# Fifteen ticks of attention: four of them in a loop on the engines, or all fifteen written out

## The chip, the cores and the metric

The kernel runs on one core of a Trainium2 chip. The metric is the device time of one execution in microseconds (us), as the median of several runs. TensorE (PE in the profile) multiplies matrices, VectorE (DVE) and ScalarE (ACT) work element by element, GpSimd (POOL) does small arithmetic and issues the scatters, and SyncE (SP) issues most of the other transfers. Each engine has its own stream of instructions. The streams meet only at semaphores: an instruction can wait until a counter has reached a value, and can raise a counter when it is done.

## The reference

128 samples have 48 tokens of 256 numbers each: 16 come from image patches and 32 from a text input. A layer of attention with running sums follows, and then a layer of eight experts, of which each token uses two.

```python
h = _L0_tok_ref(x, L0_tok_W, L0_tok_b, L0_tok_pos_emb)
h = jnp.concatenate([h, txt], axis=1)                 # (128, 48, 256)
h = h + _L0_attn_ref(_layernorm(h), ...)
#   Q = x @ WQ.T, K = x @ WK.T, running sums (cumsum) over the 48 steps of
#   projections of K and of the inverse keys, products with projections of Q,
#   a sum divided by the step's count, and a product with WO
h = h + _L0_ffn_ref(_layernorm(h), ...)
#   gate = x @ W_gate; the two best of 8 experts, softmax over the two;
#   y = relu(x @ W1[e] + b1[e]) @ W2[e] + b2[e], weighted and averaged
```

## The kernel before

The 128 samples lie on the 128 partitions, so a step is one token of every sample. Attention works on groups of four steps (`GS = 4`), and 48 steps make twelve groups (`GROUPS = 12`). It is a pipeline of **ticks**: in tick g every engine does the attention of group g, the second layer norm of group g-1, the choice of experts for group g-2, and the sending of group g-3's rows to the lists of the experts. So there are fifteen ticks, 0 to 14; the first and the last leave out the parts that don't exist. Image tokens are made in the first ticks as well.

Each engine has a function `tick(g, par)`, where `par` is the parity of g and picks one of two buffers. The order in `tick` is the order on that engine; nothing else sorts it:

- POOL: `pool_scatter(g-3)`, eight indirect DMAs (L328) that write rows of 265 numbers to the list of an expert in DRAM, and then `pool_ln2(g-1)`, four small instructions (L304, L305, L307, L309) that turn mean and variance into the factor and the shift of the second layer norm. L307 is a power.
- ACT: `act_meta(g-3)`, which completes the rows, `act_tail(g-2)` (L438), which writes normalised rows by POOL's factor and shift, and copies and scalings for attention.
- PE: projections (L914), `pe_out(g-1)` (L926, L930), `pe_t2(g-2)` (L883), which transposes the rows, `pe_gate(g-2)` (L940) and `pe_rank(g-2)`.
- DVE: running sums, `dve_h2(g-1)`, `dve_stats2(g-1)`, products of attention (L586, L593, L595, L597), the choice (`dve_choose`), the places in the lists (`dve_route(g-2)`, which ends with L659) and the low halves of the factors (L604).

A scatter of group g-3 waits for ACT's rows and for DVE's places of that group; `act_tail(g-2)` waits for POOL's layer norm of the tick before; `pe_t2` waits for ACT's rows; DVE's choice waits for PE's gate. So one group goes round POOL, ACT, PE, DVE and POOL again.

How the ticks are written differs: ticks 0 to 5 are written out, ticks 6 to 9 are two rounds of a loop on the engine whose body is two ticks, and ticks 10 to 14 are written out again. PE, DVE, ACT and POOL each have this loop. In its body g is a register, so addresses within the big tensors (`h_all`, `weights`, `shift`) and the values that a semaphore must reach are worked out on the engine. `FIRST_LOOPED = 6` sets the first looped tick.

```python
for g in range(FIRST_LOOPED):
    tick(g, g % 2)
with pool.Fori(FIRST_LOOPED // 2, GROUPS // 2 - 1) as i:
    tick(2 * i, 0)
    tick(2 * i + 1, 1)
for g in range(GROUPS - 2, GROUPS + 3):
    tick(g, g % 2)
```

After the last scatter `experts` begins: SP reads the first rows back from the lists (L1117), PE transposes them (L1335) and multiplies (L1351, L1366, L1368), in loops over tiles that stay as they are.

Of the kernel before, what the change touches and what calls it, by code (L numbers as in the profile page):

```python
# [39 lines left out]
GROUPS = STEPS // GS  # L40
IMG_GROUPS = T_IMG // GS
FIRST_LOOPED = 6
# [81 lines left out]
def attention(nc, sb_, sems, psum, ps, cst, ident, table, lists, out, out_steps, txt, xp, tok_wt, tok_b, pos,  # L124
              pack_a, pack_qk, pack_b, alphas, w1_v, w2_v, b1t, consts, w1h, w1l, w2hl, raw, w1raw, w2raw,
              b1_s, w_raw, w_high, b1_in, low_w1, low_w2):
    with ExitStack() as st:
# [206 lines left out]
        def _(pool):  # L334
# [26 lines left out]
            def tick(g, par):  # L361
                if not isinstance(g, int) or 3 <= g:
                    pool_scatter(pool, g - 3, 1 - par)
                if not isinstance(g, int) or 1 <= g <= GROUPS:
                    pool_ln2(pool, g - 1, 1 - par)
                if isinstance(g, int) and g < IMG_GROUPS:
# [34 lines left out]
        def act_ln1(act, g, par):  # L401

            i = ln1_set(g) if isinstance(g, int) else len(ln1_sets) - 1
            act.wait_ge(ln_ready[0], ln1_before(i + 1))
            if not isinstance(g, int) or g >= 1:
# [13 lines left out]
        def act_query(act, g, n, bank, dst, scaled, used):  # L420

            act.wait_ge(proj_done, 4 * g + n)
            if not isinstance(g, int) or g >= 1:
                act.wait_ge(used, g)
# [6 lines left out]
        def act_tail(act, g, par):  # L431

            act.wait_ge(ln_ready[1], g + 1)
            if not isinstance(g, int) or g >= 2:
                act.wait_ge(scattered[par], 64 * (g - par))
# [5 lines left out]
        def act_meta(act, g, par):  # L441

            if not isinstance(g, int) or g >= 2:
                act.wait_ge(scattered[par], 64 * (g - par))
# [5 lines left out]
        def act_exp(act, g):  # L450

            act.wait_ge(gsub_ready, g + 1)
            if not isinstance(g, int) or g >= 1:
                act.wait_ge(exs_ready, g)
            nc.scalar.activation(ex[:], gsub[:], ACT.Exp).then_inc(ex_ready, 1)

        def act_factors(act, g):

            act.wait_ge(factors_ready, 2 * g + 2)
            if not isinstance(g, int) or g >= 1:  # L460
# [3 lines left out]
        def act_x2t(act, g):  # L464

            if not isinstance(g, int) or g >= 1:
# [7 lines left out]
        def _(act):  # L474
# [12 lines left out]
            def tick(g, par):  # L487
                if not isinstance(g, int) or 3 <= g:
                    act_meta(act, g - 3, 1 - par)
                if not isinstance(g, int) or 2 <= g <= GROUPS + 1:  # L490
                    act_tail(act, g - 2, par)
                if not isinstance(g, int) or g < GROUPS:
                    act_query(act, g, 3, bank_p[2], q1_s, q1_scaled, q1_used)
                if isinstance(g, int) and g + 1 < IMG_GROUPS:
                    act_ln1(act, g + 1, 1 - par)
                if isinstance(g, int) and g == 0:
                    act_tok(act, 2, 0)
                    act_query(act, g, 4, bank_p[0], q2_s, q2_scaled, q2_used)
                if not isinstance(g, int) or 2 <= g <= GROUPS + 1:
                    act_x2t(act, g - 2)  # L500
                if not isinstance(g, int) or g + 1 < GROUPS:
                    act_xt(act, g + 1)
                if not isinstance(g, int) or 1 <= g < GROUPS:
                    act_query(act, g, 4, bank_p[0], q2_s, q2_scaled, q2_used)
                if not isinstance(g, int) or 2 <= g <= GROUPS + 1:
                    act_exp(act, g - 2)
                if isinstance(g, int) and g + 2 < IMG_GROUPS:
# [6 lines left out]
                if not isinstance(g, int) or IMG_GROUPS <= g + 2 < GROUPS:  # L514
                    act_ln1(act, g + 2, par)
                if not isinstance(g, int) or IMG_GROUPS - 2 <= g < GROUPS:
                    act_factors(act, g)

            for g in range(FIRST_LOOPED):
                tick(g, g % 2)  # L520
            with act.Fori(FIRST_LOOPED // 2, GROUPS // 2 - 1) as i:
                tick(2 * i, 0)
                tick(2 * i + 1, 1)
            for g in range(GROUPS - 2, GROUPS + 3):
# [55 lines left out]
        def dve_forward(dve, g):  # L580
# [3 lines left out]
            if not isinstance(g, int) or g >= 1:  # L584
# [14 lines left out]
        def dve_low_factors(dve, g):  # L599

            dve.wait_ge(f_high, g + 1)
            if not isinstance(g, int) or g >= 1:
# [3 lines left out]
        def dve_choose(dve, g, par):  # L606
# [11 lines left out]
            if not isinstance(g, int) or g >= 1:  # L618
# [4 lines left out]
        def dve_route(dve, g, par):  # L623
# [30 lines left out]
            if not isinstance(g, int) or g >= 2:  # L654
# [8 lines left out]
        def _(dve):  # L663
# [60 lines left out]
            def tick(g, par):  # L724
                if not isinstance(g, int) or g < GROUPS:
                    dve_keys(dve, g)
                if not isinstance(g, int) or 1 <= g <= GROUPS:
                    dve_h2(dve, g - 1)
                if not isinstance(g, int) or g < GROUPS:
                    dve_forward(dve, g)  # L730
                if isinstance(g, int) and g == 0:
# [3 lines left out]
                if not isinstance(g, int) or 1 <= g <= GROUPS:  # L735
                    dve_stats2(dve, g - 1, 1 - par)
                if not isinstance(g, int) or g + 1 < GROUPS:
                    dve_xt(dve, g + 1)
                if not isinstance(g, int) or 2 <= g <= GROUPS + 1:
                    dve_choose(dve, g - 2, par)  # L740
                if not isinstance(g, int) or 1 <= g < GROUPS:
                    dve_inverse(dve, g)
                if not isinstance(g, int) or 2 <= g <= GROUPS + 1:
                    dve_route(dve, g - 2, par)
                if not isinstance(g, int) or g < GROUPS:
                    dve_low_factors(dve, g)
                if isinstance(g, int) and g < IMG_GROUPS:
# [5 lines left out]
            for g in range(FIRST_LOOPED):  # L753
                tick(g, g % 2)
            with dve.Fori(FIRST_LOOPED // 2, GROUPS // 2 - 1) as i:
                tick(2 * i, 0)
                tick(2 * i + 1, 1)
            for g in range(GROUPS - 2, GROUPS + 3):
# [95 lines left out]
        def pe_t1(pe, g):  # L854

            for k in range(2):
                pe.wait_ge(xn_ready, GS * g + 2 * k + 2)
                if isinstance(g, int) and g == 0:
                    pe.wait_ge(h_sum, k + 1)
                if isinstance(g, int) and g in (1, 2):  # L860
                    pe.wait_ge(xtl_ready, 2 * (g - 1) + k + 1)
                if not isinstance(g, int) or g >= 3:
# [7 lines left out]
        def pe_t2(pe, g, par):  # L870

            for k in range(2):
                pe.wait_ge(x2_ready, GS * g + 2 * k + 2)
                if isinstance(g, int) and g == 0:
                    pe.wait_ge(h_sum, 2 * IMG_GROUPS)
                    pe.wait_ge(xtl_ready, 6)
                elif not isinstance(g, int) or g + 2 < GROUPS:
# [9 lines left out]
        def pe_keys1(pe, g):  # L887

            if not isinstance(g, int) or g >= 1:
# [3 lines left out]
        def pe_query1(pe, g):  # L893

            if not isinstance(g, int) or g >= 1:
# [22 lines left out]
        def pe_out(pe, g):  # L918

            pe.wait_ge(f_low, g + 1)  # L920
            if isinstance(g, int) and g == 0:
                pe.wait_ge(h_sum, 6)
            for k in range(2):
                if not isinstance(g, int) or g >= 1:
# [8 lines left out]
        def pe_gate(pe, g):  # L933
            pe.wait_ge(x2t_ready, 2 * g + 2)
            if not isinstance(g, int) or g >= 1:
# [8 lines left out]
        def pe_rank(pe, g, par):  # L944

            pe.wait_ge(sel_ready, g + 1)
            if not isinstance(g, int) or g >= 1:
# [11 lines left out]
        def _(pe):  # L959
# [40 lines left out]
            def tick(g, par):  # L1000
                if not isinstance(g, int) or g < GROUPS:
                    pe_keys1(pe, g)
                    pe_query1(pe, g)
                if isinstance(g, int) and g == 0:
                    pe_tok(pe, 2, 0)
                if not isinstance(g, int) or 1 <= g <= GROUPS:
                    pe_out(pe, g - 1)
                if not isinstance(g, int) or 2 <= g <= GROUPS + 1:
                    pe_t2(pe, g - 2, par)
                if not isinstance(g, int) or g < GROUPS:  # L1010
                    pe_query2(pe, g)
                if not isinstance(g, int) or g + 1 < GROUPS:
                    pe_t1(pe, g + 1)
                if isinstance(g, int) and g <= 1:
                    pe_tok(pe, 2 + g, 1 - g)
                if not isinstance(g, int) or 2 <= g <= GROUPS + 1:
                    pe_gate(pe, g - 2)
                if not isinstance(g, int) or g + 1 < GROUPS:
                    pe_keys2(pe, g + 1)
                if not isinstance(g, int) or 2 <= g <= GROUPS + 1:  # L1020
                    pe_rank(pe, g - 2, par)
                if isinstance(g, int) and g == 1:
                    pe_tok(pe, 3, 1)

            for g in range(FIRST_LOOPED):
                tick(g, g % 2)
            with pe.Fori(FIRST_LOOPED // 2, GROUPS // 2 - 1) as i:
                tick(2 * i, 0)
                tick(2 * i + 1, 1)
            for g in range(GROUPS - 2, GROUPS + 3):  # L1030
# [393 lines left out]
```

## Time and profile before

| | |
|---|---|
| median of 3 runs | 893.46 us (892.71 to 893.82) |
| the profiled execution's own time | 895.49 us |
| its span, first to last instruction | 893.5 us |
| busy: PE | 830.5 us (93%) |
| busy: DVE, POOL, ACT | 564.9, 386.0, 383.7 us |
| PE's granted clock, mean | 0.959 |

The profiled execution takes 2.03 us more than the median, and 1.99 us of it lie outside the span. Attention fills the first 260 us or so; the experts fill the rest, where PE is almost always busy. Starts are counted from the first instruction of the span. In a row of the timeline the bracket at the end is the time that the engine sat idle before the instruction, and the arrow what ended it; "issue" is idle time in which the engine waited for nothing that the profile shows.

### The profile page before, as it was taken

The page shows a single profiled execution, that of the slowest core. Times are in us where ns is not written, and L with a number is a line of the kernel's source. Part 1 is how long each engine was busy: PE and PEld are TensorE (multiplying, and loading weights), DVE is VectorE, ACT ScalarE, POOL GpSimd, SP SyncE. Part 2 cuts the span into 40 slices and gives each one's busy share as a digit, 9 for nine tenths or more (in the row PEclk, how much of TensorE's full clock was granted, in tenths as well). Part 3 has the DMA queues.
Part 4 walks back from the last instruction along what each step waited for, and adds up shares of the span by engine and source line. Part 5 has one row for each costly group of instructions (what it writes and reads, how often), then busy time and mean ns, then how long its engine had stood idle before and what let it go on. Part 6 is the DMA issues. An engine that isn't in the chain of part 4 may idle for free. (4 is left out here: it accounts for less than half of the span.)

```text
span 893.5 us, 19863 instructions
## 1 busy us (share of the span) xinstructions
PE 830.5 (93%) x5484; PEld 748.5 (84%) x5485; DVE 564.9 (63%) x1330; ACT 383.7 (43%) x929; POOL 386.0 (43%) x464
## 2 busy tenths in 40 slices
PE   8999999998507999999999999999999999999995
PEld 6777877776407999999999999999999999999994
DVE  0774888877325655855775585567557757755553
ACT  0234777664214435343533454353435344344431
POOL 1231477777742233633543354336235334533333
PEclk9999999998557999999999999999999999999998
DMA  8612232332363253343325213522533533222222
GB/s 329 258 50 83 91 130 101 135 121 105 116 183 142 36 142 49 49 111 79 48 48 142 47 25 55 140 46 45 136 53 48 118 72 49 48 45 41 43 46 32
DMA packets 52343, 81.19 MB, mean 91 GB/s; under 512 B 5360, under 2 KB 43472, under 8 KB 51920
## 3 DMA queue, kind: packets, MB, share of 16 engines
q1 hardware_dynamic: 31264, 52.87, 17.9%
q0 software_dynamic: 19584, 26.67, 17.9%
q10 hardware_dynamic: 1456, 1.19, 0.5%
q8 instruction: 17, 0.28, 0.1%
q14 instruction: 22, 0.18, 0.1%
HBM read 45.33 MB, written 35.38 MB: 90 GB/s over the span
## 5 line engine op out<-in xcount | busy, mean ns | idle before, releaser
L1366 PE MATMUL bank<-w2hl,hh 128*128 128x512 f32 x800 | 284.7, 398 | 3.7 <-DVE y L1303 3.5
L1191 POOL DMA_INDIRECT out<-y,meta_i x104 | 168.3, 1618 | 262.6 <-DVE y L1310 240.5
L1351 PE MATMUL bank<-xh,w1h 128*128 128x256 f32 (+1 forms) x832 | 235.8, 283 | 6.4 <-issue 4.8
L1351 PE MATMUL bank<-xl,w1h 128*128 128x256 f32 (+1 forms) x832 | 236.8, 285 | 0.0
L1351 PE MATMUL bank<-xh,w1l 128*128 128x256 f32 (+1 forms) x832 | 236.2, 284 | 0.0
L1242 ACT ACTIVATE hid<-bank,b_s 128x256 f32<-128x256 f32 (+1 forms) x416 | 170.7, 463 | 139.4 <-PE bank L1351 129.4
L1368 PE MATMUL bank<-w2hl,hl 128*128 128x256 f32 x800 | 223.8, 280 | 0.0
L1366 PEld LDWEIGHTS bank<-w2hl,hh 128*128 128x128 f32 x800 | 150.4, 188 | 36.7 <-issue 2.8
L1351 PEld LDWEIGHTS bank<-xh,w1h 128*128 128x128 f32 x832 | 159.9, 192 | 10.1 <-issue 8.2
L1274 DVE TENSOR_TENSOR xl<-bank,xh 128x512 fp32r<-128x512 f32 x53 | 36.6, 691 | 196.7 <-ACT xh L1223 196.2
L1351 PEld LDWEIGHTS bank<-xh,w1l 128*128 128x128 f32 x832 | 158.8, 191 | 0.0
L1351 PEld LDWEIGHTS bank<-xl,w1h 128*128 128x128 f32 x832 | 158.5, 191 | 0.0
L1294 DVE TENSOR_TENSOR hl<-hid,hh 128x512 fp32r<-128x512 f32 (+1 forms) x208 | 148.4, 714 | 7.1
L1368 PEld LDWEIGHTS bank<-w2hl,hl 128*128 128x128 f32 x800 | 150.4, 188 | 0.0
L1292 DVE CAST hh<-hid 128x512 fp32r<-128x512 f32 (+1 forms) x208 | 104.6, 503 | 30.5 <-PE bank L1368 27.0
L328 POOL DMA_INDIRECT expert_lists<-rows,dest x96 | 99.4, 1036 | 40.2 <-issue 25.6
L1255 ACT ACTIVATE y<-bank,meta_w 128x256 f32<-128x256 f32 x100 | 42.3, 472 | 159.6 <-PE bank L1368 159.3
L1172 POOL CAST meta_i<-meta_w 128x2 int32<-128x2 f32 x53 | 15.1, 285 | 93.5 <-DMA out<-y,meta_i 93.5
L1335 PE MATMUL bank<-cst,xe 128*128 128x128 f32 x212 | 32.4, 276 | 24.0 <-DMA xe<-expert_lists 24.0
L1303 DVE SCALAR_TENSOR_TENSOR y<-bank,meta_w,y 128x256 f32<-128x256 f32 x100 | 43.7, 476 | 5.6 <-ACT y L1255 5.6
L1335 PEld LDWEIGHTS bank<-cst,xe 128*128 128x128 f32 x212 | 24.7, 141 | 24.3 <-DMA xe<-expert_lists 24.3
L1310 DVE SCALAR_TENSOR_TENSOR y<-b_s,meta_w,y 128x256 f32<-128x256 f32 x100 | 43.7, 477 | 1.1 <-DVE y L1303 1.1
(151 smaller groups left out, 1036.6 us busy)
## 6 DMA issues: line engine op xcount, KB each, us to landing
raw<-in_w SPq DMA_DIRECT2D x16, 1024.0 KB, 7.1
xe<-expert_lists SPq DMA_DIRECT2D x53, 265.0 KB, 2.8
out<-h_all SPq DMA_DIRECT2D x12, 512.0 KB, 2.6
h_all<-in_txt SPq DMA_DIRECT2D x2, 2048.0 KB, 17.7
px<-in_xp SPq DMA_DIRECT2D x5, 768.0 KB, 11.5
out<-y,meta_i POOLq DMA_INDIRECT x104, 3.8
raw<-in_xp SPq DMA_DIRECT2D x2, 768.0 KB, 13.6
expert_lists<-rows,dest POOLq DMA_INDIRECT x96, 2.7
```

What stands on the lines that cost most here:

```text
L328: nc.gpsimd.indirect_dma_start(out=lists, out_offset=bass.IndirectOffsetOnAxis(ap=dest[par][:, j, c:c + 1], axis=0), in_=rows[par][:, j, : ...
L1191: nc.gpsimd.indirect_dma_start(out=out, out_offset=bass.IndirectOffsetOnAxis(ap=meta_i[:, s:s + 1], axis=0), in_=y[:, s, :], in_offset=Non ...
L1242: nc.scalar.activation(hid[:, c, 0:n], bank_s[c // 2][:, TILE * (c % 2):TILE * (c % 2) + n], ACT.Relu, bias=b1_s[:, ds(e * HC + c, 1)]).th ...
L1255: nc.scalar.activation(y1[:, s, :], bank_y[s][:, D:2 * D], ACT.Copy, scale=meta_w[:, s, ds(1 + e, 1)]).then_inc(y1_ready, SUB // subs)
L1292: nc.vector.tensor_copy(hh[:, v, 0:n], hid[:, v, 0:n]).then_inc(hh_ready, 1)
L1294: nc.vector.tensor_tensor(hl[:, v, 0:n], hid[:, v, 0:n], hh[:, v, 0:n].bitcast(F32), ALU.subtract).then_inc(hl_ready, 1)
L1303: nc.vector.scalar_tensor_tensor(y2[:, s, :], bank_y[s][:, 0:D], w, y1[:, s, :], ALU.mult, ALU.add).then_inc(y2_ready, SUB // subs)
L1310: nc.vector.scalar_tensor_tensor(y[:, s, :], b2_s[:, ds(e, 1), :].squeeze(1), w, y2[:, s, :], ALU.mult, ALU.add).then_inc(y_ready, SUB // ...
L1335: last = nc.tensor.transpose(bank_x[:, TILE * c + P * s:TILE * c + P * s + P], xe[:, s, P * c:P * c + P], ident)
L1351: last = nc.tensor.matmul(bank_s[c // 2][:, TILE * (c % 2):TILE * (c % 2) + n], w[:, d, P * c:P * c + P], x[:, d, 0:n], start=(d == 0 and ...
L1366: nc.tensor.matmul(bank_y[s][:], hh[:, c, P * s:P * s + P], w2hl[k][:, c, :], start=(c == 0), stop=False)
L1368: last = nc.tensor.matmul(bank_y[s][:, 0:D], hl[:, c, P * s:P * s + P], w2hl[k][:, c, 0:D], start=False, stop=(c == HC - 1))
```

## The change

In all four engines' programs the three loops over ticks become one Python loop over all fifteen, so that ticks 6 to 9 are written out as the others are. `FIRST_LOOPED` goes. With g always a number, the tests `not isinstance(g, int) or ...` shrink to the comparison behind them; for ticks 6 to 9 they choose the same work in the same order as the loop's body did. In the loop `act_ln1` waited for all sets of the first layer norm, and now for the set of its own group, which is one of the last two. SP's loop over the twelve stores of `h_all`, and all loops of the experts, stay. The core of the diff, for POOL (ACT, DVE and PE have the same edits):

```diff
-FIRST_LOOPED = 6
...
             def tick(g, par):
-                if not isinstance(g, int) or 3 <= g:
+                if 3 <= g:
                     pool_scatter(pool, g - 3, 1 - par)
-                if not isinstance(g, int) or 1 <= g <= GROUPS:
+                if 1 <= g <= GROUPS:
                     pool_ln2(pool, g - 1, 1 - par)
...
-            for g in range(FIRST_LOOPED):
-                tick(g, g % 2)
-            with pool.Fori(FIRST_LOOPED // 2, GROUPS // 2 - 1) as i:
-                tick(2 * i, 0)
-                tick(2 * i + 1, 1)
-            for g in range(GROUPS - 2, GROUPS + 3):
+            for g in range(GROUPS + 3):
                 tick(g, g % 2)
...
-            i = ln1_set(g) if isinstance(g, int) else len(ln1_sets) - 1
+            i = ln1_set(g)
             act.wait_ge(ln_ready[0], ln1_before(i + 1))
```

Two places show what stands in an engine's program. On POOL before, from the end of tick 5 into tick 6, the first of the loop's body (`ISA` and `REGISTER_ALU` are instructions on registers or waits on their values, `x8` counts alike rows):

```order
L309 TENSOR_TENSOR shift<-nmean_0,rstd 128x4
L372 UNCONDITIONAL_BRANCH
L372 ISA
L323 ISA
L324 REGISTER_ALU
L328 DMA expert_lists<-rows,dest 51200x265 x8
L303 REGISTER_ALU
L304 TENSOR_TENSOR veps_1<-mv_1,eps 128x4
L305 TENSOR_SCALAR nmean_1<-mv_1 128x4
L306 ISA
L307 ISA
L307 TENSOR_TENSOR rstd<-veps_1,rsq 128x4
```

The same place on POOL now:

```order
L308 TENSOR_TENSOR shift<-nmean_0,rstd 128x4
L327 DMA expert_lists<-rows,dest 51200x265 x8
L303 TENSOR_TENSOR veps_1<-mv_1,eps 128x4
L304 TENSOR_SCALAR nmean_1<-mv_1 128x4
L306 TENSOR_TENSOR rstd<-veps_1,rsq 128x4
```

The scatters and the layer norm's instructions are the same and in the same order; the branch and the register instructions are gone (line numbers are one lower).

On DVE before, the end of the places of a group in the loop's first tick (`dest` holds the places, `f_l` is L604's result):

```order
L637 ISA
L637 TENSOR_TENSOR seldest<-place,sel 128x32
L639 TENSOR_SCALAR rev<-place 128x32
L642 RECIPROCAL exinv<-exsum 128x4
L644 TENSOR_TENSOR rev<-rev,sel 128x32
L646 ISA
L646 TENSOR_REDUCE last<-seldest 128x4
L648 REGISTER_ALU
L648 SCALAR_TENSOR_TENSOR weights<-exs,exinv 128x32
L652 TENSOR_REDUCE revmax<-rev 128x4
L656 TENSOR_SCALAR dest<-last 128x4
L658 REGISTER_ALU
```

The same place on DVE now:

```order
L626 TENSOR_TENSOR seldest<-place,sel 128x32
L628 TENSOR_SCALAR rev<-place 128x32
L631 RECIPROCAL exinv<-exsum 128x4
L633 TENSOR_TENSOR rev<-rev,sel 128x32
L635 TENSOR_REDUCE last<-seldest 128x4
L637 SCALAR_TENSOR_TENSOR weights<-exs,exinv 128x32
L641 TENSOR_REDUCE revmax<-rev 128x4
L645 TENSOR_SCALAR dest<-last 128x4
```

Here too only the register instructions between them are gone.

## Rows read from the trace of the kernel before

**Rows 1.** Timeline of POOL, first scatters, ticks 4 to 11: start, us, instruction, idle.

```profile
114.39 1.08 POOL L328 DMA_INDIRECT expert_lists<-rows,dest  x1 [0.70 <-ACT rows L438]
...
127.14 1.08 POOL L328 DMA_INDIRECT expert_lists<-rows,dest  x1 [0.70 <-ACT rows L438]
...
140.14 1.08 POOL L328 DMA_INDIRECT expert_lists<-rows,dest  x1 [1.02 <-ACT rows L438]
...
153.56 1.08 POOL L328 DMA_INDIRECT expert_lists<-rows,dest  x1 [0.84 <-ACT rows L438]
...
167.44 1.08 POOL L328 DMA_INDIRECT expert_lists<-rows,dest  x1 [1.16 <-ACT rows L438]
...
181.23 1.08 POOL L328 DMA_INDIRECT expert_lists<-rows,dest  x1 [0.83 <-ACT rows L438]
...
195.02 1.08 POOL L328 DMA_INDIRECT expert_lists<-rows,dest  x1 [0.34 <-issue]
...
208.06 1.08 POOL L328 DMA_INDIRECT expert_lists<-rows,dest  x1 [0.70 <-ACT rows L438]
```

**Rows 2.** Timeline of POOL: first and last layer norm instruction, ticks 5 and 6.

```profile
137.22 0.23 POOL L304 TENSOR_TENSOR veps<-mv,eps 128x4 f32<-128x4 f32 x1
...
138.91 0.21 POOL L309 TENSOR_TENSOR shift<-nmean,rstd 128x4 f32<-128x4 f32 x1
...
150.72 0.22 POOL L304 TENSOR_TENSOR veps<-mv,eps 128x4 f32<-128x4 f32 x1
...
152.53 0.20 POOL L309 TENSOR_TENSOR shift<-nmean,rstd 128x4 f32 x1 [0.17 <-POOL rstd L307]
```

**Rows 3.** Timelines of ACT and DVE: rows behind POOL's shift, and the last place.

```profile
126.47 2.08 ACT L438 ACTIVATE rows<-h_all,shift,rstd 128x256 f32<-128x256 f32 x4 [0.72 <-POOL shift L309]
...
138.31 0.16 DVE L659 TENSOR_SCALAR dest<-revmax 128x4 int32<-128x4 f32 x1
```

**Rows 4.** Timeline of PE: `pe_out`'s first matmul, ticks 5, 6, 8, 9 and 10.

```profile
126.43 0.50 PE L926 MATMUL bank<-g_bias,ones 33*128 33x512 f32 x1 [0.24 <-DVE f_l L604]
...
139.20 0.49 PE L926 MATMUL bank<-g_bias,ones 33*128 33x512 f32 x1 [0.27 <-DVE f_l L604]
...
165.90 0.49 PE L926 MATMUL bank<-g_bias,ones 33*128 33x512 f32 x1 [0.69 <-DVE f_l L604]
...
181.77 0.49 PE L926 MATMUL bank<-g_bias,ones 33*128 33x512 f32 x1
...
194.68 0.50 PE L926 MATMUL bank<-g_bias,ones 33*128 33x512 f32 x1 [0.40 <-DVE f_l L604]
```

**Rows 5.** Timelines of POOL and SP: first scatter of tick 14, experts' first load.

```profile
245.58 0.97 POOL L328 DMA_INDIRECT expert_lists<-rows,dest  x1 [1.43 <-DVE dest L659]
...
264.18 0.39 SPq L1117 DMA_DIRECT2D xe<-expert_lists  x1
```

**Rows 6.** Windows: stretch, its us, POOL busy (instructions), PE's clock, DMA share, GB/s.

```profile
127.14:140.14 13.00, 9.67 (x12) 1.00 0.33 124
140.14:195.02 54.88, 41.73 (x48) 0.94 0.32 118
195.02:234.12 39.10, 30.06 (x36) 0.80 0.34 125
```

**Rows 7.** Timelines of POOL and DVE: a scatter beside L586 in ticks 5 and 6.

```profile
129.81 0.97 POOL L328 DMA_INDIRECT expert_lists<-rows,dest  x1 [0.30 <-issue]
...
129.80 0.73 DVE L586 TENSOR_TENSOR factors<-q_s,c 128x512 f32<-128x512 f32 x1
...
142.80 1.47 POOL L328 DMA_INDIRECT expert_lists<-rows,dest  x1 [0.30 <-issue]
...
142.74 0.69 DVE L586 TENSOR_TENSOR factors<-q_s,c 128x512 f32<-128x512 f32 x1
```

**Rows 8.** Windows: PE busy and its granted clock in tick 8.

```profile
167.44:181.23 13.79, 13.51 (x67) 0.75 0.32 117
```

**Rows 9.** Timeline of PE: the first matmul of the experts' second tile.

```profile
280.98 0.58 PE L1351 MATMUL bank<-xh,w1h 128*128 128x256 f32 x1 [2.79 <-issue]
```

More of the change, by code:

```diff
@@ L422, in act_query @@
             act.wait_ge(proj_done, 4 * g + n)
-            if not isinstance(g, int) or g >= 1:
+            if g >= 1:
                 act.wait_ge(used, g)
@@ L452, in act_exp @@
             act.wait_ge(gsub_ready, g + 1)
-            if not isinstance(g, int) or g >= 1:
+            if g >= 1:
                 act.wait_ge(exs_ready, g)
@@ L464, in act_x2t @@
         def act_x2t(act, g):
-            if not isinstance(g, int) or g >= 1:
+            if g >= 1:
                 act.wait_ge(gate_done, g)
@@ L513, in tick @@
                         act_tok(act, 3, 1)
-                if not isinstance(g, int) or IMG_GROUPS <= g + 2 < GROUPS:
+                if IMG_GROUPS <= g + 2 < GROUPS:
                     act_ln1(act, g + 2, par)
-                if not isinstance(g, int) or IMG_GROUPS - 2 <= g < GROUPS:
+                if IMG_GROUPS - 2 <= g < GROUPS:
                     act_factors(act, g)
[L519 to L524, printed above, removed]
+            for g in range(GROUPS + 3):
                 tick(g, g % 2)
@@ L583, in dve_forward @@
             dve.wait_ge(c_sum, GS * g + GS + 1)
-            if not isinstance(g, int) or g >= 1:
+            if g >= 1:
                 dve.wait_ge(f_high, g)
@@ L601, in dve_low_factors @@
             dve.wait_ge(f_high, g + 1)
-            if not isinstance(g, int) or g >= 1:
+            if g >= 1:
                 dve.wait_ge(out_done, 2 * g)
@@ L751, in tick @@
                         dve_stats1(dve, i)
[L753 to L758, printed above, removed]
+            for g in range(GROUPS + 3):
                 tick(g, g % 2)
@@ L873, in pe_t2 @@
                 pe.wait_ge(x2_ready, GS * g + 2 * k + 2)
-                if isinstance(g, int) and g == 0:
+                if g == 0:
                     pe.wait_ge(h_sum, 2 * IMG_GROUPS)
                     pe.wait_ge(xtl_ready, 6)
-                elif not isinstance(g, int) or g + 2 < GROUPS:
+                elif g + 2 < GROUPS:
                     pe.wait_ge(xtl_ready, 2 * (g + 2) + k + 1)
@@ L887, in pe_keys1 @@
         def pe_keys1(pe, g):
-            if not isinstance(g, int) or g >= 1:
+            if g >= 1:
                 pe.wait_ge(q2_scaled, GS * g)
@@ L893, in pe_query1 @@
         def pe_query1(pe, g):
-            if not isinstance(g, int) or g >= 1:
+            if g >= 1:
                 pe.wait_ge(q1_scaled, GS * g)
@@ L920, in pe_out @@
             pe.wait_ge(f_low, g + 1)
-            if isinstance(g, int) and g == 0:
+            if g == 0:
                 pe.wait_ge(h_sum, 6)
             for k in range(2):
-                if not isinstance(g, int) or g >= 1:
+                if g >= 1:
                     pe.wait_ge(h2_ready, 2 * (g - 1) + k + 1)
@@ L934, in pe_gate @@
             pe.wait_ge(x2t_ready, 2 * g + 2)
-            if not isinstance(g, int) or g >= 1:
+            if g >= 1:
                 pe.wait_ge(gate_copied, g)
@@ L946, in pe_rank @@
             pe.wait_ge(sel_ready, g + 1)
-            if not isinstance(g, int) or g >= 1:
+            if g >= 1:
                 pe.wait_ge(carry_ready, g + 1)
```

91 lines of the change are left out of this document (43 added, 48 removed).

## The prediction

> **What bounds the kernel now.** I read the page's slices first, to find where attention ends, then the timeline of POOL through ticks 4 to 14, and then the timelines of DVE, ACT and PE beside it. Only attention changes, so the question is which engine sets the pace of a tick there.
>
> It is POOL. Its first scatter of a tick starts at 114.39, 127.14, 140.14, 153.56, 167.44, 181.23, 195.02 and 208.06 [rows 1]. The reader is to see two things in these rows. First, the idle time ahead of them is the same 0.70 us in written-out ticks that lie far apart (4, 5 and 11), although the profile names ACT's rows as releaser; rows that this scatter needs were written a tick earlier, and the last place was done at 138.31 + 0.16 = 138.47 while POOL's layer norm ran on to 138.91 + 0.21 = 139.12 [rows 2, 3]. So the 0.70 us is what POOL needs to begin, not a wait, and POOL never waits for another engine until tick 14. Second, ACT is the one that waits: `act_tail` starts at 126.47 after 0.72 us idle for POOL's shift [rows 3]. PE is nearly as tight, with 0.24 and 0.27 us idle for DVE in a tick [rows 4].
>
> The delay reaches the end undiminished. POOL's layer norm of tick 12 releases ACT's last rows, these release PE's gate and DVE's places, and tick 14's first scatter waits 1.43 us for those, at 245.58; seven more follow, and SP's load that opens the experts is issued at 264.18 [rows 5]. The experts' loops are the same in both kernels. A microsecond won by POOL before tick 12 is thus a microsecond of the whole time, as long as DVE's places don't come late.
>
> **The change part by part.** A written-out tick in its clean form takes POOL 127.14 - 114.39 = 12.75 us. From tick 5's first scatter to tick 10's are 195.02 - 127.14 = 67.88 us [rows 1], for five ticks: tick 5, which is written out but ends in the entry to the loop, and the four looped ones. Five clean ticks would be 63.75 us. So 4.13 us lie here, and they fall into two parts.
>
> *Part A, the loop itself.* The gaps ahead of the first scatter are 1.02 (entry), 0.84, 1.16 (the jump back), 0.83 and 0.34 (exit), where a written-out tick has 0.70 [rows 1]: 0.32 + 0.14 + 0.46 + 0.13 - 0.36 = 0.69 us. The layer norm takes 152.53 + 0.20 - 150.72 = 2.01 us with its waits on registers, against 139.12 - 137.22 = 1.90 us without [rows 2]: 0.11 us, four times, 0.44 us. Together 1.13 us. All of it lies on POOL's path and goes with the register instructions.
>
> *Part B, longer instructions.* POOL is busy 41.73 us in the four looped ticks, against 9.67 us in tick 5 [rows 6]: 41.73 - 4 x 9.67 = 3.05 us. The same twelve instructions run in each, so they were held up. Two pairs of rows show by what [rows 7]. In tick 6 a scatter starts at 142.80, 0.06 us into DVE's L586 (142.74 to 143.43), and takes 1.47 us instead of 0.97; in tick 5 the same scatter starts at 129.81, 0.01 us after L586, and takes 0.97. POOL is held when it starts inside a DVE instruction that reads both inputs from SBUF, until about its end; DVE has five long ones in a tick (L586, L593, L595, L597, L604). The Trainium skill says so too (SBUF — State Buffer, Who interferes with whom): a DVE instruction with two SBUF inputs and a GpSimd one that reads SBUF exclude each other, and the one issued second blocks fully. By that rule the scatter at 129.81 would have been held as well, and each written-out tick would pay for it: 0.6 us, as an estimate, or 2.4 us in four ticks and a time of 891.7. The row shows no hold, so the sum goes by the row.
>
> What of part B goes is a question of phase, not of the loop. Tick 5 has none. In the three written-out ticks 10 to 12 POOL is busy 30.06 - 3 x 9.67 = 1.05 us longer [rows 6]. With ticks 4 and 5 clean that is 1.05 / 5 = 0.21 us a tick, and I let the four ticks keep 4 x 0.21 = 0.84 us. So 3.05 - 0.84 = 2.21 us go. The bounds are 0 (the phase stays as bad as in the loop) and 3.05 plus the 1.05 of ticks 10 to 12, whose phase changes too. I choose nearer to the written-out rows, since DVE's own register instructions, which spread its work in the loop, go as well.
>
> *The other engines.* ACT, DVE and PE lose their branches and register instructions. They wait for POOL, so that saves nothing by itself; it keeps their places ahead of POOL. What is late next is DVE's place: it is there 0.65 us before POOL asks (138.47 against 139.12), and the round of PE and DVE, from one `pe_out` to the next, is 139.20 - 126.43 = 12.77 us in written-out form [rows 4], a hair longer than POOL's 12.75. So a tick can't fall below about 12.75 us, and the sum doesn't assume it. The wait of `act_ln1` on its own set instead of all sets costs nothing: POOL's program has those layer norms done by tick 1.
>
> *Sum.* 1.13 + 2.21 = 3.34 us less. Against the profiled execution: 895.49 - 3.34 = 892.15 us; against the median of the runs, which is 2.03 us lower, 893.46 - 3.34 = **890.1 us**.
>
> **The rivals.** *The collisions stay.* DVE and POOL meet as badly in written-out ticks 6 to 9 as in the loop, and only part A goes: 893.46 - 1.13 = 892.3 us. For it: 129.81 misses L586 by a hundredth of a microsecond [rows 7], so a tick needs little to slip into a hold, and tick 10, which is written out, took 208.06 - 195.02 = 13.04 us. Against it: two clean ticks in a row.
>
> *PE and DVE become the bound through the clock.* In tick 8 PE's granted clock is 0.75 on average [rows 8], a mix of its two levels (2.4 and 1.2 GHz), after ticks in which PE idled more (0.69 us ahead of 165.90). The round then took 181.77 - 165.90 = 15.87 us, and POOL's slow ticks hid it. If the clock falls again, the round needs 3 x 12.77 + 15.87 = 54.18 us for the four ticks, where it took 194.68 - 139.20 = 55.48 [rows 4]. PE gains 1.3 us, and POOL, which has 0.65 us in hand before it waits for a place, 1.95: 891.5 us. For it: the dip is in this profile. Against it: PE idles only some 0.25 us in a written-out tick [rows 4], and the clock is 1.00 in tick 5 [rows 6].
>
> *Slower: the longer code isn't there in time.* Written-out ticks 8 and 9 are code that must be brought in, where the loop's second round ran what was there. The nearest price is a wait for nothing that the profile shows: 2.79 us on PE where the experts begin a new tile [rows 9]. One such stall in each of ticks 6 to 9, on an engine of the round, is 4 x 2.79 = 11.2 us: 893.46 - 3.34 + 11.2 = 901.3 us. It decides from the second stall on (2 x 2.79 = 5.6 against 3.34). Against it: ticks 3 to 5 and 10 to 12 are the same code written out, and POOL's gap is 0.70 there all the same [rows 1]. The Trainium skill is against it as well (Runtime: NRT & Kernel Launch, Instruction fetch mechanics): prefetch is sequential, and it is a taken branch that breaks it; by that the loop pays and straight code doesn't, and the jump back cost POOL 1.16 - 0.83 = 0.33 us here, which part A holds already.
>
> That the change doesn't do what it says is shut out by the order of the instructions: branch and register instructions are gone, and nothing else has moved.
>
> **How the numbers follow.** I give the forecast (890.1) 0.56, staying collisions (892.3) 0.21, the clock rival (891.5) 0.14, stalls on code (901.3) 0.06, and 0.03 to a slip of the clock at the experts' start that I can't place. A difference of 0.2% is 1.79 us, about what a measurement of this kernel can tell from no change; so faster means below 891.67. Nearly all of the forecast lies there, a bit over half of the clock rival and a fifth of the collisions: 0.54 + 0.08 + 0.04 = 0.66. Slower is the stalls and part of the rest, 0.07. The same: 0.27. The range's low end is all of parts A and B gone with the 1.05 us of ticks 10 to 12: 893.46 - 1.13 - 3.05 - 1.05 = 888.2; its high end takes in the rival of the collisions with the 0.4 us that single runs lie above their median: 892.7.
>
> **What would show it.** Right: POOL's first scatters of ticks 6 to 10 lie 12.75 to 13.0 us apart, with 0.70 us idle ahead of each; the layer norm takes 1.9 us everywhere; POOL's busy time in ticks 6 to 9 is 39 to 40 us; SP's first load starts some 3.3 us earlier, and the experts take as long as before. Part B wrong: scatters of about 1.4 us in ticks 6 to 9 beside L586, L593 or L595. The clock rival: a stretch at half clock in these ticks, and POOL idle for more than 0.70 us with DVE's place as releaser. Stalls: idle time ended by "issue" on PE, DVE or ACT in ticks 6 to 9. The whole is wrong if attention ends 3 us earlier and the time doesn't follow.

## The result and the profile after

The changed kernel is slower. Its median is 899.71 us (898.61 to 900.29) against 893.64 us for the kernel before, measured beside it: a ratio of 1.0067, 95% interval [1.005, 1.0085], or 6.07 us more. The forecast was 890.1 us. The profiled execution of the changed kernel took 898.61 us with a span of 896.1 us; the kernel before had 893.5 us, so the two traces differ by 2.6 us. That is less than the medians do, because the trace of before is of one of its longer executions and that of the changed kernel of its shortest. (The section on the profile before puts 1.99 of the 2.03 us over the median outside the span. But 1.9 to 2.0 us lie outside in every execution of that kernel recorded beside the experiments, so the 2.03 us lie within.) The changed kernel has 2.5 to 2.9 us outside. Line numbers of the experts are 21 lower than before, and those of POOL's scatters one lower.

Attention became shorter, as the prediction said. The timeline of POOL in the changed kernel, first scatters of ticks 5 to 10, 13 and 14 with one layer norm (start, us, instruction, idle ahead of it):

```profile
127.15 1.08 POOL L327 DMA_INDIRECT expert_lists<-rows,dest  x1 [0.70 <-ACT rows L432]
...
139.93 1.08 POOL L327 DMA_INDIRECT expert_lists<-rows,dest  x1 [0.70 <-ACT rows L432]
...
150.08 0.24 POOL L303 TENSOR_TENSOR veps<-mv,eps 128x4 f32<-128x4 f32 x1
...
151.79 0.21 POOL L308 TENSOR_TENSOR shift<-nmean,rstd 128x4 f32<-128x4 f32 x1
152.70 1.08 POOL L327 DMA_INDIRECT expert_lists<-rows,dest  x1 [0.69 <-ACT rows L432]
...
165.41 1.08 POOL L327 DMA_INDIRECT expert_lists<-rows,dest  x1 [0.69 <-issue]
...
178.19 1.08 POOL L327 DMA_INDIRECT expert_lists<-rows,dest  x1 [0.71 <-ACT rows L432]
...
190.89 1.08 POOL L327 DMA_INDIRECT expert_lists<-rows,dest  x1 [0.69 <-ACT rows L432]
...
230.41 1.08 POOL L327 DMA_INDIRECT expert_lists<-rows,dest  x1 [1.39 <-ACT rows L432]
...
241.44 0.97 POOL L327 DMA_INDIRECT expert_lists<-rows,dest  x1 [1.00 <-DVE dest L648]
```

Ticks 6 to 9 now take 12.70 to 12.78 us, where they took up to 13.88 [rows 1]; the layer norm takes 151.79 + 0.21 - 150.08 = 1.92 us [rows 2]. The windows of POOL's busy time (the fifth pair of numbers) over the same two stretches as in [rows 6]:

```profile
127.15:139.93 12.78, 12.53 (x77) 10.13 (x77) 11.39 (x43) 9.28 (x25) 9.77 (x13) 1.00 0.34 127
139.93:190.89 50.96, 50.03 (x302) 40.48 (x302) 45.44 (x169) 37.08 (x97) 38.97 (x49) 1.00 0.35 128
```

38.97 us in four ticks, 2.76 less than the 41.73 of before. Part of that is the one trace of before: three more kernels with looped ticks follow below (e2, e9, e11), and there the same 48 instructions take 39.86, 40.47 and 40.85 us. SP's load that opens the experts is issued 4.22 us earlier than in [rows 5], as SP's timeline shows, and behind it PE's with the first transpose of the experts:

```profile
259.96 0.39 SPq L1096 DMA_DIRECT2D xe<-expert_lists  x1
```

```profile
262.83 1.12 PE L1314 MATMUL bank<-cst,xe 128*128 128x128 f32 x4 [23.76 <-DMA xe<-expert_lists]
```

The loss is behind this. From PE's first transpose (262.83) to the end of the span are 896.1 - 262.83 = 633.3 us; in the kernel before that transpose starts at 267.01, and 893.5 - 267.01 = 626.5 us are left. So the experts, whose code is the same, take 6.8 us more. PE's transposes open each of the 53 tiles, and their starts give every tile's length. Two tiles hold the loss, the seventeenth and the thirty-first. PE's timeline in the changed kernel, transposes of the seventeenth tile and the next, and of the thirty-first and the next:

```profile
444.45 0.60 PE L1314 MATMUL bank<-cst,xe 128*128 128x128 f32 x4
447.77 0.79 PE L1345 MATMUL bank<-w2hl,hh 128*128 128x512 f32 x1 [2.72 <-DVE y L1282]
...
460.72 0.60 PE L1314 MATMUL bank<-cst,xe 128*128 128x128 f32 x4
...
612.15 0.60 PE L1314 MATMUL bank<-cst,xe 128*128 128x128 f32 x4
615.23 0.79 PE L1345 MATMUL bank<-w2hl,hh 128*128 128x512 f32 x1 [2.48 <-DVE y L1282]
...
628.08 0.38 PE L1314 MATMUL bank<-cst,xe 128*128 128x128 f32 x2
```

and in the kernel before:

```profile
449.75 0.60 PE L1335 MATMUL bank<-cst,xe 128*128 128x128 f32 x4
...
450.68 0.50 PE L1366 MATMUL bank<-w2hl,hh 128*128 128x512 f32 x1 [0.32 <-DVE y L1303]
...
462.09 0.60 PE L1335 MATMUL bank<-cst,xe 128*128 128x128 f32 x4
...
612.88 0.60 PE L1335 MATMUL bank<-cst,xe 128*128 128x128 f32 x4
...
625.34 0.60 PE L1335 MATMUL bank<-cst,xe 128*128 128x128 f32 x4
```

460.72 - 444.45 = 16.27 us against 12.34: 3.93 more. The thirty-first tile loses 3.47 in the same way, 15.93 us against 12.46. The other tiles differ by 0.5 us at most, but for the second, which is 1.67 us shorter: PE's granted clock is at half there for 6.8 us in the trace of before (0.50 from 280.30 to 287.10) and for 3.4 us in the changed kernel's (0.50 from 277.00 to 280.40). PE waits for DVE's `y`, so the reason is on DVE. Its timeline in the changed kernel at both places:

```profile
431.61 2.29 DVE L110 TENSOR_TENSOR w1l<-raw,w1h 128x2048 fp32r<-128x2048 f32 x1
437.50 0.69 DVE L1253 TENSOR_TENSOR xl<-bank,xh 128x512 fp32r<-128x512 f32 x1 [3.59 <-issue]
438.10 4.83 DVE L1271 CAST hh<-hid 128x512 fp32r<-128x512 f32 x1
...
446.16 0.69 DVE L1273 TENSOR_TENSOR hl<-hid,hh 128x512 fp32r<-128x512 f32 x1
...
605.37 0.69 DVE L1253 TENSOR_TENSOR xl<-bank,xh 128x512 fp32r<-128x512 f32 x1 [3.85 <-issue]
```

and in the kernel before at the first of them:

```profile
437.37 2.29 DVE L111 TENSOR_TENSOR w1l<-raw,w1h 128x2048 fp32r<-128x2048 f32 x1
440.39 0.69 DVE L1274 TENSOR_TENSOR xl<-bank,xh 128x512 fp32r<-128x512 f32 x1 [0.73 <-ACT xh L1223]
441.00 0.42 DVE L1292 CAST hh<-hid 128x512 fp32r<-128x512 f32 x1
...
444.31 4.72 DVE L1292 CAST hh<-hid 128x512 fp32r<-128x512 f32 x1
449.07 0.69 DVE L1294 TENSOR_TENSOR hl<-hid,hh 128x512 fp32r<-128x512 f32 x1
```

After the split of the first weights (`w1l`), DVE now stands still for 3.59 us with nothing that the profile shows to wait for. The split is the last work in the body of the loop over pairs of experts (`pairs_of_experts`, three rounds, so two jumps back), and the next instruction is the first of the next round. Before, `xl` waited 0.73 us for ACT there. The long CAST beside POOL's split of the second weights is in both (4.83 and 4.72 us); from the start of `w1l` to the last `hl` are 446.16 + 0.69 - 431.61 = 15.24 us against 449.07 + 0.69 - 437.37 = 12.39. PE then idles 2.72 us instead of 0.32, and its granted clock falls. The windows of the changed kernel behind the two waits, where the number after the five pairs is the clock (it is 1.00 from 450.6 to 454.0 in the kernel before):

```profile
447.70:451.10 3.40, 3.33 (x10) 2.85 (x11) 1.64 (x4) 0.66 (x2) 1.89 (x2) 0.50 0.03 2
...
615.00:618.40 3.40, 3.17 (x10) 2.69 (x11) 1.64 (x5) 0.82 (x2) 1.73 (x2) 0.51 0.00 0
```

3.4 us at half clock (1.2 GHz) are 1.7 us of lost work, as an estimate; with 2.72 - 0.32 = 2.40 us of idle time that is 4.1 us, close to the 3.93 measured. What DVE stands still for can be seen in the DMA queues. Of the queue that carries instructions (packets, MB, share), in the 16 us from 424 to 440 of the changed kernel and in the 16 us from 430 to 446 of the kernel before:

```profile
q14 instruction: 5, 0.04, 0.8%
```

```profile
q14 instruction: 1, 0.01, 0.1%
```

Over the whole span that queue moves 33 packets (0.27 MB, 8.2 KB each) in the changed kernel and 22 (0.18 MB) in the one before.

### The profile page after: what moved, and what is told of

Its sections match the earlier page's. It is cut to its first block and busy times, and to the rows that moved or that the text cites. A ratio compares the mean times of both kernels' runs of the same rounds, so it can differ in the third digit from the quotient of the medians.

```text
span 896.1 us, 19605 instructions
## 1 busy us (share of the span) xinstructions
PE 831.1 (93%) x5484; PEld 749.3 (84%) x5485; DVE 562.4 (63%) x1330; ACT 383.0 (43%) x929; POOL 381.2 (43%) x464
## 5 line engine op out<-in xcount | busy, mean ns | idle before, releaser
L1273 DVE TENSOR_TENSOR hl<-hid,hh 128x512 fp32r<-128x512 f32 (+1 forms) x208 | 152.6, 734 | 7.1
L1271 DVE CAST hh<-hid 128x512 fp32r<-128x512 f32 (+1 forms) x208 | 99.4, 478 | 33.7 <-PE bank L1347 30.4
```

Of the source, the lines that this page charges most:

```text
L1271: nc.vector.tensor_copy(hh[:, v, 0:n], hid[:, v, 0:n]).then_inc(hh_ready, 1)
L1273: nc.vector.tensor_tensor(hl[:, v, 0:n], hid[:, v, 0:n], hh[:, v, 0:n].bitcast(F32), ALU.subtract).then_inc(hl_ready, 1)
```

## The experiments

My theory after the comparison: DVE's jump back in the loop over pairs of experts fetches its code anew, and whether it must depends on where that loop stands in DVE's program. Written-out ticks make DVE's program ahead of it 64 instructions longer, as the kernel lists them; in the compiled programs the shifts of the kernels whose other engines are written out are up to 7 smaller (57 for the changed kernel), which alters no reading below. Rivals: written-out ticks as such bring the wait, on DVE or on another engine; or a loop that begins earlier meets another phase of the transfers. To move the loop without touching the work, instructions that only raise an unused counter stand at a place where DVE waits 22 us for PE anyway. The table holds all runs. Shift is how many instructions the loop stands further on in DVE's program than in the kernel before; jump waits are the idle times ended by "issue" ahead of `xl`; packets are those of q14; start is PE's first transpose, and experts is the span less that start. Each ratio is to the kernel before as measured beside that kernel (medians of 893.64 to 894.34), and start, experts, waits and packets are of one profiled execution each.

| kernel | ticks written out on | shift | jump waits | packets | start | experts | median | ratio [95%] |
|---|---|---|---|---|---|---|---|---|
| before | none | 0 | none | 22 | 267.01 | 626.5 | 893.64 | 1 |
| after | all four | 64 | 7.4 us | 33 | 262.83 | 633.3 | 899.71 | 1.0067 [1.005, 1.0085] |
| e1 | all four | 128 | none | 23 | 262.80 | 625.0 | 891.63 | 0.997 [0.9958, 0.9982] |
| e2 | none | 64 | 7.0 us | 33 | 265.83 | 633.5 | 902.74 | 1.01 [1.0071, 1.0128] |
| e3 | POOL, ACT, PE | 0 | none | 22 | 262.71 | 626.7 | 891.98 | 0.997 [0.9956, 0.9984] |
| e4 | DVE | 64 | 7.6 us | 33 | 268.49 | 635.8 | 903.71 | 1.0097 [1.0077, 1.0116] |
| e5 | all four | 96 | none | 23 | 263.07 | 626.0 | 889.85 | 0.9956 [0.9941, 0.997] |
| e6 | all four | 160 | 7.5 us | 34 | 262.19 | 633.1 | 899.26 | 1.0062 [1.0042, 1.0082] |
| e7 | POOL | 0 | none | 22 | 264.23 | 624.9 | 890.71 | 0.9958 [0.9943, 0.9973] |
| e8 | all four | no loop on DVE | 0.3 us | 28 | 262.68 | 626.1 | 891.06 | 0.9961 [0.9946, 0.9976] |
| e9 | none | 32 | 6.3 us | 33 | 265.82 | 632.5 | 902.96 | 1.0102 [1.0085, 1.0119] |
| e10 | all four | 192 | 7.5 us | 34 | 263.37 | 635.1 | 899.59 | 1.0055 [1.0038, 1.0072] |
| e11 | none | 128 | none | 23 | 265.61 | 624.5 | 893.59 | 0.9997 [0.9987, 1.0007] |

### The wait without the change, and the change without the wait

e1 is the changed kernel, and e2 the kernel before, each with 64 counter instructions on DVE:

```diff
             nc.vector.memset(c12[:, :, GS - 1, :], 0.0).then_inc(c_sum, 1)
+            for _ in range(64):
+                dve.sem_inc(dve_waited, 1)
             dve.wait_ge(alpha_in, 16)
```

> All engines' ticks written out, as in the change, and 64 instructions that only raise a counter nobody waits for put at the start of VectorE's program, where it waits 22 us for TensorE anyway. VectorE's later code lies 128 instructions further on than in the kernel before, instead of 64. Theory (place of VectorE's code): the experts lose time because VectorE's code for them lies 64 instructions further on, and at the two jumps back of the loop over pairs of experts it waits some 3.6 us each for its next instructions. If what counts is the place within a stretch of 128 instructions, both waits go: 4 to 5 us faster than the kernel before, about 889. Rival (clock): the two half-clock stretches in the experts came by themselves; nothing changes, about 899.7. Rival (length of code): more code is worse; 899 to 903.

> The kernel before, with its loops over ticks, and the same 64 counter instructions at the start of VectorE's program, so that its later code lies where the change puts it. Theory (place of VectorE's code): the two waits of some 3.6 us for instructions at the jumps back come without the change: 6 to 8 us slower than the kernel before, about 900.5. Rivals (clock, or length of the written-out code on all engines): as the kernel before, within 1 us of 893.6.

The places changed sides: the changed kernel lost its waits and became faster than the kernel before (0.997); the kernel before, whose ticks are still looped, got them and became 1% slower. The waits of DVE in e2 (total, times, longest):

```profile
DVE xl L1276 <- issue: 7.0, 2, 3.5
```

So the wait is not a matter of written-out ticks, nor of when the experts begin. (e11 below begins them at 265.61, beside e2's 265.83, and has none.) The experts of e2 take 633.5 us instead of 626.5, and its tile behind the first jump back is as much longer as the changed kernel's (3.99 us against 3.93).

### One engine at a time

e3 writes the ticks out on POOL, ACT and PE and leaves DVE's loop; e4 writes them out on DVE alone; e7 on POOL alone. For the engines named, each has this edit (e3 three times, e4 and e7 once):

```diff
-            for g in range(FIRST_LOOPED):
-                tick(g, g % 2)
-            with pool.Fori(FIRST_LOOPED // 2, GROUPS // 2 - 1) as i:
-                tick(2 * i, 0)
-                tick(2 * i + 1, 1)
-            for g in range(GROUPS - 2, GROUPS + 3):
+            for g in range(GROUPS + 3):
                 tick(g, g % 2)
```

> Ticks written out on GpSimd, ScalarE and TensorE; VectorE keeps its loop, so its code for the experts lies where it lay in the kernel before. Theory (place of VectorE's code): no waits for instructions in the experts, and most of the gain in attention: 2 to 4 us faster than the kernel before, about 890.5. Rival (the other engines' code): GpSimd's, ScalarE's or TensorE's longer code brings the loss; about 897 to 900.

> Ticks written out on VectorE alone; the other engines keep their loops. Theory (place of VectorE's code): the two waits in the experts are there, and little of attention's gain, since GpSimd keeps its loop: 5 to 8 us slower than the kernel before, about 900. Rival (the other engines' code): no loss in the experts, 892 to 894.

> Ticks written out on GpSimd alone; ScalarE, TensorE and VectorE keep their loops. Theory of the prediction (GpSimd sets the pace; its own gaps and layer norm are part A, 1.13 us; the rest is its collisions with VectorE): the experts begin 1 to 2 us earlier than before, since VectorE's timing, and with it most collisions, stays as in the loop; 892 to 893. Rival (every engine's loop overhead is on the round): no gain, 893.5 to 894.3. No waits of VectorE for instructions in the experts either way.

With DVE's program as it was (e3, e7) there is no wait at the jump, and both are faster than the kernel before. DVE alone (e4) brings the whole loss. These runs also split the gain in attention. POOL alone moves PE's first transpose to 264.23, which is 1.5 us of the 2.9 between the looped kernels e2, e9 and e11 (265.75 in the mean) and the six that are written out on all four engines (262.82). The rest comes with ACT and PE: e3 is at 262.71 without DVE's share. The whole time doesn't show that rest: e7's ratio (0.9958) is no worse than e3's (0.997) or e1's. Part of what offsets it is a cost outside the span: the medians of what lies outside are 1.9 to 2.0 us in the kernels that keep the loops of ACT and PE (before, e2, e4, e7, e9, e11) and 2.5 to 2.9 us in the seven where both are written out. Why is open.

Writing out DVE alone doesn't help attention. The windows of ticks 6 to 9 in e4, and in e7 behind it:

```profile
140.22:196.38 56.16, 53.00 (x311) 41.70 (x310) 46.60 (x171) 37.23 (x97) 42.48 (x49) 1.00 0.31 116
```

```profile
140.21:192.56 52.35, 49.97 (x301) 40.46 (x301) 46.37 (x169) 37.61 (x98) 39.85 (x49) 1.00 0.34 124
```

POOL is busy 42.48 us in e4, more than in any of the four kernels with all loops (39.86 to 41.73), and PE's first transpose starts at 268.49. But this is the trace of e4's longest execution (906.26 us; the others took 902.94 to 904.00), and its median is only 0.9 us above those of e2 and e9, so that DVE alone makes attention worse is not shown. Nor does writing out POOL make its instructions shorter by itself: e7 has 39.85 us, and e2, with all loops, 39.86.

### How far to move

e5 and e6 are the changed kernel with 32 and with 96 of the counter instructions of e1.

> As the run with 64 counter instructions at the start of VectorE's program, all ticks written out, but with 32: VectorE's code for the experts lies 96 instructions further on than in the kernel before. Theory (place of VectorE's code, in stretches of 128 instructions): this tells where the bad places are. If only some places in a stretch are bad, the time is either about 891.5 (no waits) or about 899.7 (two waits of some 3.6 us). Theory that 64 is the one bad place is weak; I expect the waits to be there, 899.7. Rival (the time follows the number of instructions, not their place): in between, about 895.

> The same with 96 counter instructions: VectorE's code for the experts lies 160 instructions further on than in the kernel before, 32 modulo 128. Theory (place of VectorE's code): either about 891.5 or about 899.7, nothing between; I expect no waits, 891.5. Rival (number of instructions): a little above the run with 64, 892 to 893.

I had guessed the border on the wrong side, and both single guesses failed: a shift of 96 is free of waits and 160 has them. What held is that there is nothing between: a kernel has both waits or none. DVE's timeline at the first jump back in e5, and in e6 behind it:

```profile
431.44 2.29 DVE L111 TENSOR_TENSOR w1l<-raw,w1h 128x2048 fp32r<-128x2048 f32 x1
434.47 0.69 DVE L1256 TENSOR_TENSOR xl<-bank,xh 128x512 fp32r<-128x512 f32 x1 [0.74 <-ACT xh L1205]
```

```profile
431.01 2.29 DVE L111 TENSOR_TENSOR w1l<-raw,w1h 128x2048 fp32r<-128x2048 f32 x1
436.50 0.69 DVE L1256 TENSOR_TENSOR xl<-bank,xh 128x512 fp32r<-128x512 f32 x1 [3.20 <-issue]
```

(Two of the idle times that make up e6's 7.5 us in the table are 0.49 us each, within the body.) 0, 96 and 128 without waits, 64 and 160 with them: that looks like a place modulo 128.

### No jump back

e8 is the changed kernel with the loop over pairs of experts written out on DVE alone, so that its jump back is gone:

```diff
-            with eng.Fori(0, E // 2 - 1) as i:
-                for k in range(2):
-                    body(2 * i + k, k, True, True)
+            if eng is nc.vector:
+                for e in range(E - 2):
+                    body(e, e % 2, True, True)
+            else:
+                with eng.Fori(0, E // 2 - 1) as i:
+                    for k in range(2):
+                        body(2 * i + k, k, True, True)
```

> All ticks written out as in the change, nothing put ahead, and in VectorE's program the loop over pairs of experts written out too, so that it never jumps back over a pair. Theory (the wait belongs to the jump back): the two waits of some 3.6 us go, 890 to 892. Rival (any place in VectorE's longer code can wait, jump or not): waits of some 3 us at other experts, 897 to 905.

The two waits go (0.3 us is left at another place), and the ratio is 0.9961. DVE's timeline where the first jump back was:

```profile
431.26 2.29 DVE L111 TENSOR_TENSOR w1l<-raw,w1h 128x2048 fp32r<-128x2048 f32 x1
433.97 0.69 DVE L1258 TENSOR_TENSOR xl<-bank,xh 128x512 fp32r<-128x512 f32 x1 [0.42 <-ACT xh L1207]
```

The same work in the same order runs on without a wait of that kind, so the wait belongs to the jump.

### The period, tried where it could fail

e9 and e11 are the kernel before with 32 and 128 counter instructions, e10 is the changed kernel with 128 (shift 192).

> The kernel before (four loops), with 32 counter instructions in VectorE's program after its first memset: the loop over pairs of experts stands 32 instructions further on than in the kernel before, at a place that was not tried yet. If what counts is the place modulo 128 instructions, as the shifts tried so far allow (0, 96, 128 without waits; 64, 160 with), 32 is the place of 160 and VectorE's waits for nothing visible (row xl, L1253 + 20 lines, about 7 us in 2) are there: 6 to 9 us over the kernel before, 900 to 903 us. If a shift of 64 or more is what it takes and the period is chance, no waits: 893 to 895 us.

> All ticks written out, with 128 counter instructions in VectorE's program: the loop over pairs of experts is 192 further on than in the kernel before. Place modulo 128: 192 is the place of 64, where the changed kernel has its waits, so two waits of 3 to 4 us again at row xl, and 898 to 901 us. If the waits follow no period, or more distance only makes them rarer: as with 64 more (891.6 us).

> The kernel before (four loops), with 128 counter instructions in VectorE's program: shift 128, the place of 0 modulo 128. Place modulo 128: no waits at row xl, the time of the kernel before within 2 us (892 to 896). If any longer program of VectorE that is not written out waits (as with 64 and with its ticks alone): 900 to 904 us.

All three came out as the place modulo 128 says: waits at 32 and at 192, none at 128. DVE's timeline in e9 and in e11 behind it, with 96 instructions between the two kernels' places:

```profile
434.27 2.29 DVE L111 TENSOR_TENSOR w1l<-raw,w1h 128x2048 fp32r<-128x2048 f32 x1
439.70 0.69 DVE L1276 TENSOR_TENSOR xl<-bank,xh 128x512 fp32r<-128x512 f32 x1 [3.14 <-issue]
```

```profile
433.97 2.29 DVE L111 TENSOR_TENSOR w1l<-raw,w1h 128x2048 fp32r<-128x2048 f32 x1
437.00 0.69 DVE L1276 TENSOR_TENSOR xl<-bank,xh 128x512 fp32r<-128x512 f32 x1 [0.74 <-ACT xh L1225]
```

```profile
q14 instruction: 6, 0.05, 0.0%
```

and the other five with waits 6 or 7, but the six loops without waits (before, e1, e3, e5, e7, e11) have no packet at all on that queue. Without waits DVE thus runs the later rounds from what it has, and with them the loop's code comes in again in every round. Not all of that is at the jump: the six kernels with waits also have two idle times of 0.4 us ended by "issue" ahead of `w1h`, in the changed kernel at 350.31 and 682.86, within the body.

The tiles place the whole price. The sixteenth, seventeenth, thirtieth and thirty-first tile together take 56.2 to 56.9 us in the six kernels with waits and 47.7 to 48.3 in the seven without, 8.5 us apart in the mean, while the other 49 tiles don't differ (577.4 and 577.7). In the changed kernel the clock is at half behind both waits and nowhere else between 300 and 870 us; in the seven without waits it is 1.00 throughout.

What is left open is why 0 and 96 are good places and 32 and 64 bad ones; the loop on DVE was not tried at a shorter length.

## Why the prediction was wrong

**The sum was nearly right, for attention.** Part A came out as worked out: gaps of 0.69 to 0.71 us, a layer norm of 1.92 us. Part B was to be 2.21 us. POOL is busy 2.76 us less in ticks 6 to 9 than in the trace of before, but only 0.9 to 1.9 less than in e2, e9 and e11, so part B's size rests on which trace of a looped kernel one takes. From tick 5 to tick 10 are now 190.89 - 127.15 = 63.74 us, the five clean ticks that the prediction gave as the limit. The profile shows 4.2 us at the experts' start instead of 3.34; against the three looped kernels of the table behind before, the written-out ones gain the 2.9 us of above. The trace of before has PE's clock at 0.75 in tick 8 [rows 8], and e2, with 1.00 in ticks 6 to 9, starts 1.2 us earlier than before, at 265.83. But e11 has a shorter dip (0.97 in these ticks) and starts at 265.61, so whether the dip cost the 1.2 us, or POOL's slow ticks hid it as the prediction put it, is not shown. Without waits the whole time goes with the sum: the ratios of e1, e5 and e8 have a mean of 0.9962, or 3.4 us, where 3.34 was the sum. That it is so close is partly luck: within the span these three gain 3.4 to 4.4 us by their medians, and they lose 0.5 to 0.9 us outside it, a term that the prediction didn't have.

**The step that failed** is "the experts' loops are the same in both kernels. A microsecond won by POOL before tick 12 is thus a microsecond of the whole time". The loops are the same, but they stand elsewhere in DVE's program, and that cost more than attention won. The price can be read off twice, between kernels that differ in the place alone. With looped ticks: e2 and e9 have ratios of 1.01 and 1.0102, e11 0.9997, which is 0.0104 x 893.6 = 9.3 us. With written-out ticks: after, e6 and e10 have a mean of 1.0061 against 0.9963 of e1 and e5, which is 8.8 us. 8.5 us stand in the four tiles at the jumps. (The changed kernel's experts are only 6.8 us longer than before's because the second tile of before's trace lasted 1.67 us longer, with its clock at half.) -3.4 + 8.8 = 5.4 us, against 6.07 measured, whose interval runs from 4.5 to 7.6.

**The rivals.** "The longer code isn't there in time" had the right kind of wait, and its time (901.3) lies near the result, but for the wrong reason: it put the stalls into ticks 6 to 9, on straight code, and on PE, DVE and ACT no idle time there is ended by "issue". It was argued down with the gaps of the written-out ticks [rows 1], which tell of straight code alone; the one jump back that was looked at, POOL's, cost 0.33 us and was taken for the price of all. The Trainium skill (Runtime: NRT & Kernel Launch, Instruction fetch mechanics) says that a taken branch whose target is out of the engine's window must fetch it before it goes on. The prediction used that for the loop that the change removes, and not for the loops that it leaves. The waits of 3.59 and 3.85 us agree with the rule; e11 and the kernel before, which take the same jump without one, show that it depends on the place. Staying collisions are refuted by 38.97 us of POOL's busy time, and the clock rival by a clock of 1.00 from 139.93 to 190.89.

**What would show it.** The list named this outcome as its last point, attention ending 3 us earlier and the time not following. The experts' unchanged length was named as a sign and given no chance of its own. That attention's gain reaches its end was right: the 4.13 us won by tick 10 are 4.14 at tick 14's first scatter (241.44 against 245.58 [rows 5]), though by another way than told, since POOL now waits in tick 13 already (1.39 us instead of 0.71, for ACT's rows) and less in tick 14 (1.00 instead of 1.43).

## What to carry to other kernels

Code ahead of a loop can move the loop: where a change alters an engine's count of instructions, look at every jump back behind it, on each engine, for idle time ended by "issue", and compare the packets of the instruction queue (22 against 33 here) before the cause is looked for in the changed part. A version that is faster than both kernels, by 0.4%, is the written-out one with the loop at another place (e5, 0.9956) or, safer against the next edit, without DVE's jump back (e8, 0.9961); writing out POOL's ticks alone, which leaves DVE's program as it is, gives as much (e7, 0.9958).

## What the runs showed of the hardware

- The same 48 instructions of GpSimd in ticks 6 to 9 took 38.80 to 39.12 us in the six kernels with all ticks written out, and 39.86 to 41.73 in the four with all loops.
- The time outside the span was 1.9 to 2.0 us where ACT's and PE's ticks were looped, and 2.5 to 2.9 us where both were written out (medians).
